# Setup as a side chain, four early loads of x, and the last routed pass with its two chunks overlapped

## The diff under test

Six loads (x of batch 0, two rope tables, the identity, two weights of the first projection) are all that `setup` still waits for. All other loads and the derived tensors become a side chain `late`, at ticks -22 to 14, whose temporaries lie in the ring of probability tiles; the first score matmul waits for its end. The x of batches 1 to 3 is loaded at tick -31 by the same chain. For batch 0 the four-step split of q into bf16 parts is done by VectorE instead of GpSimd. The bias row is split as 11 rows of 128 instead of one row of 1408. In the last routed pass the gate starts 11 ticks after the run, not 6, and the chunks start 9.5 and 13.5 ticks after the gate, each with buffers of its own, as side lists of their own. In all passes the mixing of shared result and x moves from the gate into each chunk.

```diff
+LAST_GATE = 11
+FIRST_TICK = -32
...
 def setup(nc, d, w, al):
...
+    w.x0 = sb("x0", [P, TT, D])
+    first.append((w.x0[:], d.x[0].rearrange("(t p) c -> p t c", p=P)))
+    load("rope_c", [P, T], d.rope_c, needed=first)
+    load("ident", [P, P], d.ident, needed=first)
+    load("a1_wT", [P, 3 * D], d.a1_wT, needed=first)
+    load("rope_s", [P, T], d.rope_s, needed=first)
+    load("a1_swapT", [P, 2 * D], d.a1_swapT, needed=first)
...
             @block.vector
             def _(dve):
...
-                for ring in (w.q_ring, w.k_ring):
-                    v.memset(ring[64:SCORE_ROWS].bitcast(U32), 0)
-                dve.wait_ge(loaded, 16 * n_loads)
-                dve.wait_ge(pool_loaded, 16 * n_pool)
...
+                nc.vector.memset(w.q_ring[64:SCORE_ROWS].bitcast(U32), 0)
+                dve.wait_ge(loaded, 16 * len(first))
+                nc.vector.tensor_scalar(w.a1_wT[:, 0:D], w.a1_wT[:, 0:D], HD ** -0.5, None, ALU.mult)
+                nc.vector.tensor_scalar(w.a1_swapT[:, 0:D], w.a1_swapT[:, 0:D], HD ** -0.5, None, ALU.mult)
...
-    windows = {(0, 0): (-1 - chain_steps(0), 1.0)}
+    windows = {(0, 0): (-1 - chain_steps(0), 1.0), (0, LATE): (-22, 1.0)}
...
-        first = 64 * (r + 1) + LAG + POST_LAG + (6 if R == 3 else 0)
+        first = 64 * (r + 1) + LAG + POST_LAG
+        if R == 3:
+            windows[R, GATE] = (first + LAST_GATE, pace)
+            windows[R, EXPERT0] = (first + LAST_GATE + 9.5, pace)
+            windows[R, EXPERT1] = (first + LAST_GATE + 13.5, pace)
+            routed.append((R, GATE))
+            continue
...
-        return Sides([Interleave([chain(*part) for part in parts]) for parts in (order, routed)])
+        return Sides([Interleave([chain(*part) for part in parts]) for parts in (order, routed, [(0, LATE)], [(3, EXPERT0)], [(3, EXPERT1)])])
...
+        def e_set(R, ch):
+
+            second = R == 3 and ch == 1
...
             def _(sp):
                 def load(s, i):
 
+                    if (s, i) in ((0, 0), (1, 0), (2, 0), (3, 0)):
+                        return
...
+                def late(s, i):
+                    yield -9
+                    for b in range(1, HALF):
+                        sp.dma_start(x[b][:], x_in[0][b]).then_inc(c.x_loaded[b], 16)
+                    for dst, src in late_loads[:n_sp]:
+                        sp.dma_start(dst, src).then_inc(c.late_in, 16)
+                    yield 25.2
+                    sp.wait_ge(c.bilinear, 1)
+                    sp.dma_start(d.mh_scratch, t_mh).then_inc(c.bilinear_out, 16)
...
                 def load_stacks(G):
 
                     r, g = groups[G]
+                    if G == 0:
+                        sp.wait_ge(c.ring_zeroed, 1)
...
+                    if G == 0 and i == 0:
+                        pe.wait_ge(c.late_done, 1)
+                        pe.wait_ge(c.b_in, 16 * NPART)
...
             @block.vector
             def _(dve):
...
+                def late(s, i):
...
+                    yield 0.5
+                    v.memset(w.k_ring[64:SCORE_ROWS].bitcast(U32), 0).then_inc(c.ring_zeroed, 1)
+                    yield 14
+                    dve.wait_ge(c.late_in, 16 * len(late_loads))
+
+                    link(v.tensor_reduce(t_max, t_tw, AX.X, ALU.max))
+                    v.tensor_scalar(t_max, t_max, -2.0, None, ALU.mult).then_inc(c.tmax, 1)
...
+                    yield 36
+                    dve.wait_ge(c.uw_in, 48)
+                    v.tensor_copy(w.uw[0:NHEX, 0:H * NHEX].rearrange("d (e h) -> d h e", h=H),
+                                  t_uw_heads.rearrange("d (h e) -> d h e", h=H)).then_inc(c.late_done, 1)
...
+                    if s == 0:
+                        yield 6
+                        dve.wait_ge(c.qk32, 2)
+                        yield from split(qk32[1][:], rest[1][:], parts[1], c.q_split, 0, c.q_parts, 6)
...
-                    yield 21.9
-                    dve.wait_ge(c.e_gs, 16 * MT * (R + 1))
-                    if R > 0:
-                        dve.wait_ge(c.scattered, 16 * MT * R)
-                    for ch in range(MT):
-                        last = v.scalar_tensor_tensor(out=e_res[:, ch, :], in0=e_shg[:, ch, :], scalar=wt[:, ch, 0:1],
-                                                      in1=e_xg[:, ch, :], op0=ALU.mult, op1=ALU.add)
-                    last.then_inc(c.e_mix, 1)
-
                 def expert(R, ch):
...
+                    yield 15.2
+                    dve.wait_ge(c.e_gs, 16 * MT * (R + 1))
+                    if R > 0:
+                        dve.wait_ge(c.scattered, 16 * MT * R)
+                    v.scalar_tensor_tensor(out=e_res[:, ch, :], in0=e_shg[:, ch, :], scalar=wt[:, ch, 0:1],
+                                           in1=e_xg[:, ch, :], op0=ALU.mult, op1=ALU.add).then_inc(c.e_mix, 1)
```

More of the change, by code:

```diff
@@ L52 @@
 RB, SB = 4, 3
+LAST_GATE = 11
+BIAS_ROWS = 3 + 2 * E * HID // D
+FIRST_TICK = -32
 ALL_TICKS = 1 << 30
@@ L141, in setup, with load @@
     sb = al.sb
-    loads = []
-    def load(name, shape, src, dt=F32):
+    first, rest = [], []
+    def load(name, shape, src, dt=F32, needed=rest):
         t = sb(name, shape, dt)
-        loads.append((t[:], src))
+        needed.append((t[:], src))
         w[name] = t
         return t
-    load("ident", [P, P], d.ident)
+    w.x0 = sb("x0", [P, TT, D])
[5 more added lines that the diff above has]
+    load("a1_swapT", [P, 2 * D], d.a1_swapT, needed=first)
     load("ident_bf", [P, P], d.ident_bf, BF16)
@@ L184, in setup @@
     w.vx = sb("vx", [P, V_RING, TT, H, HD + 1])
-    loads.append((w.k_ring[MAX_ROW:MAX_ROW + 2], d.max_ones))
+    rest.append((w.k_ring[MAX_ROW:MAX_ROW + 2], d.max_ones))
     load("w_r", [P, D], d.W_rT)
@@ L195, in setup @@
     w.ones3 = sb("ones3", [NPART, P], BF16)
[L196 to L199, removed]
+    w.bias3 = sb("bias3", [NPART, BIAS_ROWS * D], BF16)
+    w.a1_bout, w.sb12, w.b2_bout = (w.bias3[:, D * i:D * i + D] for i in range(3))
+    w.eb = [w.bias3[:, 3 * D + E * HID * i:3 * D + E * HID * (i + 1)] for i in range(2)]
     w.avg = sb("avg", [P, P])
@@ L227, in setup @@
[L227 to L239, removed]
@@ L252, in setup @@
[L252 to L263, removed]
-        loaded = tmp.sem("loaded")
@@ L266, in setup @@
[L266 to L277, removed]
@@ L288, in _ @@
             def _(sp):
-                for dst, src in all_loads[0::3]:
+                for dst, src in first[0::2]:
                     sp.dma_start(dst, src).then_inc(loaded, 16)
[L291 to L304, removed]
             @block.scalar
             def _(act):
-                for dst, src in all_loads[1::3]:
+                for dst, src in first[1::2]:
                     act.dma_start(dst, src).then_inc(loaded, 16)
[L310 to L317, removed]
             @block.gpsimd
             def _(pool):
-                nc.gpsimd.memset(w.uw[:], 0.0).then_inc(zeroed, 1)
-                for dst, src in all_loads[2::3]:
-                    pool.dma_start(dst, src).then_inc(pool_loaded, 16)
+                nc.gpsimd.memset(w.eps[:], EPS)
+                nc.gpsimd.memset(w.neg_half[:], -0.5)
+                nc.gpsimd.memset(w.uw[:], 0.0)
                 nc.gpsimd.memset(w.ones[:], 1.0)
@@ L351, in _ @@
             @block.vector
             def _(dve):
-                count = [0]
-                def link(ins):
-                    count[0] += 1
-                    ins.then_inc(chain, 1)
-                    dve.wait_ge(chain, count[0])
-                v = nc.vector
-                for ring in (w.q_ring, w.k_ring):
-                    v.memset(ring[64:SCORE_ROWS].bitcast(U32), 0)
-                dve.wait_ge(loaded, 16 * n_loads)
-                dve.wait_ge(pool_loaded, 16 * n_pool)
-                link(v.tensor_reduce(tmax[:], tw[:], AX.X, ALU.max))
@@ L414, in _ @@
-                for c in range(MT):
-                    link(v.scalar_tensor_tensor(out=same[:, c, :], in0=gl[:], scalar=fl[:, c:c + 1],
-                                                in1=earlier[:, c, :], op0=ALU.is_equal, op1=ALU.mult))
-                link(v.tensor_reduce(dup[:], same[:], AX.X, ALU.max))
-                for half in range(2):
-                    link(v.tensor_tensor(other[:, half], other[:, half], dup[:], ALU.add))
-                link(v.scalar_tensor_tensor(out=fs[:], in0=other[:], scalar=float(B * T), in1=local[:],
-                                            op0=ALU.mult, op1=ALU.add))
@@ L422, in _ @@
-                link(v.tensor_copy(w.scatter_idx[:, 0], fs[:]))
-                for half in range(2):
-                    link(v.scalar_tensor_tensor(out=fs[:, half], in0=other[:, half], scalar=float(B * T), in1=fl[:],
-                                                op0=ALU.mult, op1=ALU.add))
-                v.tensor_copy(w.scatter_idx[:, 1], fs[:])
-                dve.wait_ge(bias_ps, 1)
-                v.tensor_tensor(w.sw3g[HID:HID + 1, :], ps_c[HID:HID + 1, 0:D], sb3[HID:HID + 1, :], ALU.add)
```

(100 more changed lines are left out.)

252 lines of the change are left out of this document (121 added, 131 removed).

## What the kernel has to compute

```python
x = x + attn_a0(ln(x)); x = x + ffn0(ln(x))     # rope, 16 heads of 8
x = x + attn_b0(ln(x)); x = x + ffn0(ln(x))     # tanh scores + bilinear bits, causal
x = x + attn_a1(ln(x)); x = x + moe(ln(x))      # plain softmax, then routed
x = x + attn_b1(ln(x)); x = x + moe(ln(x))      # alibi, causal, then routed

def moe(x):                                     # E = 8 experts, H = 64
    sh = LN(silu(x @ sw1.T + sb1) * (x @ sw2.T + sb2)) * g + b
    shared_out = sh @ sw3.T + sb3
    x_moe = x[index_b, index_t]                 # M = 256 rows
    ... # sigmoid scores, top 1 of 8, softmax of (shared, expert) -> weights
    h1 = einsum('md,ehd->meh', x_moe, ew1) + eb1
    h2 = einsum('md,ehd->meh', x_moe, ew2) + eb2
    z = LN(silu(h1) * h2) * g2 + b2
    out_all = einsum('meh,edh->med', z, ew3) + eb3
    return shared_out.at[index_b, index_t].set(
        shared_out[index_b, index_t] * shared_w + out_all[m, top1] * expert_w)
```

## The kernel as it stood

| | before |
|---|---|
| median of 3 | 2161.46 us |
| profiled execution, its own time | 2163.98 us |
| its span | 2162.2 us |
| granted TensorE clock, mean | 0.933 |
| PE busy | 1815.2 us (84%) |
| DVE busy | 1644.1 us (76%) |
| ACT busy | 1269.0 us (59%) |
| POOL busy | 605.2 us (28%) |

### One profiled run, no edit

One profiled execution on the slowest core, in us unless ns is written; L12 is line 12 of the kernel. 1 busy time (PEld: TensorE's weight loads), 2 busy tenths in 40 slices (PEclk: granted clock), 3 DMA queues, 4 the chain that ended last, 5 costly groups with the idle time before them and its releaser, 6 DMA issues.

```text
span 2162.2 us, 44686 instructions
## 1 busy us (share of the span) xinstructions
PE 1815.2 (84%) x15933; PEld 797.2 (37%) x15933; DVE 1644.1 (76%) x3951; ACT 1269.0 (59%) x2893; POOL 605.2 (28%) x728
## 2 busy tenths in 40 slices
PE   1598888898898889888888898888888888988974
PEld 0133333444333333232333443333334445555542
DVE  5698875888887888787667888887877757777752
ACT  0156667999665555455558998665555435554540
POOL 4233233333221122133333333221212322223112
PEclk9699999999998999999999999998999979999985
DMA  2221233342121212112123432122222212222100
GB/s 56 87 71 49 61 88 98 113 126 78 47 56 51 71 61 65 43 54 60 50 77 103 114 100 69 50 66 64 62 63 80 63 50 82 82 84 69 52 23 12
DMA packets 126387, 148.79 MB, mean 69 GB/s; under 512 B 42853, under 2 KB 102607, under 8 KB 126164
## 3 DMA queue, kind: packets, MB, share of 16 engines
q1 hardware_dynamic: 122980, 142.68, 22.5%
q0 software_dynamic: 1360, 2.43, 0.5%
q10 hardware_dynamic: 1826, 0.83, 0.1%
HBM read 101.65 MB, written 43.71 MB: 67 GB/s over the span
## 4 chain that ended last, share of the span: by engine, by line
PE 44%; DVE 28%; issue 8%; ACT 8%; POOL 5%; DMA 3%; SPq 1%; POOLq 0%; ACTq 0%; DVEq 0%
DVE n_neg_max L1961 13%; PE n_ps_o L1282 12%; PE n_ps_st L806 5%; PE n_ps_max L806 5%; PE n_ps_max L1026 4%; ACT n_probs L1425 3%; PE n_ps_max L803 2%; DVE n_stats L1643 2%; ACT n_probs L1440 2%; PE n_ps_st L803 2%; DVE n_o_t L1996 2%; PE n_ps_max L1239 1%; PE n_ps_max L1080 1%; PE n_ps_max L1016 1%; DVE n_probs L1984 1%
## 5 line engine op out<-in xcount | busy, mean ns | idle before, releaser
L1425 ACT ACTIVATE n_probs<-n_ps_st 128x512 f32<-128x512 f32 (+3 forms) x2048 | 1005.9, 525 | 719.0 <-PE n_ps_st L806 276.0
L1961 DVE TENSOR_REDUCE n_neg_max<-n_ps_max 128x1 f32<-128x512 f32 x1376 | 884.6, 667 | 278.4 <-PE n_ps_max L806 108.3
L806 PE MATMUL n_ps_st<-w_q_ring,w_k_ring 98*128 98x512 bf16 (+7 forms) x1536 | 501.9, 336 | 15.4 <-ACT n_probs L1425 14.3
L1282 PE MATMUL n_ps_o<-n_probs,w_vx 128*9 128x512 f32 (+3 forms) x4096 | 441.7, 539 | 2.0 <-DVE n_o_t L1996 1.3
L806 PE MATMUL n_ps_max<-w_k_ring,w_q_ring 96*128 96x512 bf16 (+3 forms) x1024 | 347.6, 357 | 57.4 <-DVE n_neg_max L1961 27.0
L1984 DVE SCALAR_TENSOR_TENSOR n_probs<-n_probs,w_alpha,n_ps_max 128x256 f32<-128x256 f32 (+3 forms) x512 | 265.8, 538 | 77.4 <-ACT n_probs L1425 41.3
L1440 ACT ACTIVATE n_probs<-n_probs 128x256 f32<-128x256 f32 (+3 forms) x512 | 254.4, 499 | 3.1 <-DVE n_probs L1984 2.7
L1472 POOL TENSOR_TENSOR n_ve<-n_mv,w_eps 128x4 f32<-128x4 f32 x80 | 16.0, 200 | 817.6 <-DVE n_mv L1648 676.3
L803 PE MATMUL n_ps_max<-w_k_ring,w_q_ring 96*32 96x512 bf16 x2048 | 216.8, 402 | 22.8 <-DVE n_neg_max L1961 10.5
L803 PE MATMUL n_ps_st<-w_q_ring,w_k_ring 98*32 98x512 bf16 x2048 | 213.4, 399 | 0.2
L806 PEld LDWEIGHTS n_ps_st<-w_q_ring,w_k_ring 98*128 98x128 bf16 (+1 forms) x1536 | 152.8, 100 | 155.4 <-ACT n_probs L1425 64.8
(11 more groups left out here) (287 smaller groups left out, 2198.2 us busy)
## 6 DMA issues: line engine op xcount, KB each, us to landing
w_q_ring<-q_scratch SPq DMA_DIRECT2D x384, 96.0 KB
w_k_ring<-k_scratch SPq DMA_DIRECT2D x96, 288.0 KB
n_hq_ring<-u_scratch SPq DMA_DIRECT2D x96, 156.0 KB
k_scratch<-n_k_parts SPq DMA_DIRECT2D x32, 384.0 KB, 3.8
q_scratch<-n_q_parts SPq DMA_DIRECT2D x32, 384.0 KB, 3.2
w_k_ring<-k_scratch SPq DMA_DIRECT2D x96, 96.0 KB
u_scratch<-n_k_parts SPq DMA_DIRECT2D x8, 288.0 KB
u_scratch<-n_k_parts SPq DMA_DIRECT2D x24, 96.0 KB
```

What stands on the lines that cost most here:

```text
L806: return nc.tensor.matmul(out, stack[:, j, P * t:P * t + P], moving, start=True, stop=stop)
L1282: last = nc.tensor.matmul(ps_o[32 * j:32 * j + HD + 1, q0:T], vx[:, r % V_RING, k, GH * g + j, :], probs[(16 * G + GH * k + j) % P_RING][: ...
L1425: return nc.scalar.activation(probs[e % P_RING][:, 0:n], ps_st[:, e % SB, 0:n], function)
L1961: v.tensor_reduce(neg_max[:, n % 2, qt, heads[0]:heads[-1] + 1], ps_max[:, r % RB, 0:keys * len(heads)].rearrange("p (j k) -> p j k", k=keys),
```

## On the chip

Faster: a run takes 2.2% less time than it did.

| | before | after |
|---|---|---|
| median (4 runs each) | 2161.55 us | 2112.81 us |
| lowest to highest | 2158.81 to 2172.2 | 2107.51 to 2118.41 |
| ratio of the two, 95% interval | | 0.9775 (0.9752 to 0.9798) |
| profiled execution, its own time | 2163.98 us | 2107.51 us |
| its span | 2162.2 us | 2105.7 us |

The change saves 48.7 us. The profiled execution of after is the quickest of its four, so its span (56.5 us shorter) overstates the gain.

A forecast was written before the change was run, and what follows sets the result against it. The prediction took the middle 2,000 us as bound by TensorE and VectorE in turn, and both ends as serial. Start 26 us plus end 22 us made 48 us off 2161.5, about 2113 us, range 2097 to 2134.

The forecast's parts named there:

- The forecast for it was 26 us: Start of the kernel: 28 us earlier, less a charge of 5, plus 3, summed to 26 us saved.
- First statistics 28 us earlier: Start: batch 0 needs six loads, estimated in at 10 to 13 us, so its first statistics move forward about 28 us.
- A charge of 5 us for the setup arithmetic: Start: 18.7 us of setup before VectorE's first max reductions, partly filling 14.3 us of idle time, costs 5 us.
- 3 us for the missing wait for x of batch 1: Start: the wait of 3.7 us for batch 1's x goes, as it is loaded long ahead; counted as 3.
- The forecast was 22 us: Tail, last routed pass: 12 to 13 us from less trailing plus 9 from starting early, 22 us saved in sum.
- the second chunk was to trail by 5 us instead of 17.8: Tail: chunks side by side share GpSimd, PE and VectorE; the second trails by an estimated 5 us, saving 12 to 13.
- both chunks start ahead of the end of the gate: Tail: chunks start before the gate ends; up to 12 us open, 9 counted because the last shared-expert pass competes for engines.
- The room of 12 us: Tail: chunk input is there 29.8 us before the first result, a chunk needs 17.8, so up to 12 us are open.
- no change between the two ends: Middle: the 2,000 us bound by TensorE and VectorE in turn keep their work; little of the gain is given back.
- The strongest way to the other side: All 32 runs: VectorE's new queue order and moved mixing stall each 2 us, 64 us, about 2177; slower by over 1%: 0.02.

## Afterwards

### Why the prediction was right, and which step of it failed

The prediction was 2113 us (2097 to 2134); 2112.81 us was measured. The time was hit, but one step of the sum failed, and it was luck that the errors cancelled.

The main cause is the start. Before, batch 0 could ask for its x only when all loads and all setup arithmetic had ended; after, it needs six loads. Its first statistics moved from 40.6 to 9.8 us, and those of batch 1 from 76.3 to 45.5, 30.8 us earlier. With the new setup and the early loads alone, and the last routed pass as before, the kernel took 2132.0 us against 2163.1 (ratio 0.9843, 0.9807 to 0.988). The forecast for it was 26 us, and 30.8 came. It had three terms:

- First statistics 28 us earlier: it was 30.8, because the six loads were in at 6.6 us and not at 10 to 13.
- A charge of 5 us for the setup arithmetic that now stands in front of the first max reductions: the way from the first statistics to the first max reduction became 3.7 us longer. Of these 2.5 are this arithmetic; 1.1 are a later first product, for ScalarE issued twelve loads ahead of its first copy, which came 2.7 us later for it. The arithmetic takes 11.7 us there instead of 18.7: three VectorE instructions that stood beside long GpSimd ones take 5.6 us less, two weight scalings of 1.3 us together moved ahead of the first statistics, and a copy of 0.2 us moved behind. The rest fell into time in which VectorE had waited.
- 3 us for the missing wait for x of batch 1: it was 3.7, as the trace before had it.

The second gain is the tail, the last routed pass with its two chunks of rows side by side. With that part alone the kernel took 2148.9 us against 2160.3 (ratio 0.9941, 0.9918 to 0.9964). The forecast was 22 us; 12.0 came in the trace. One of its two steps held: the second chunk was to trail by 5 us instead of 17.8, and it trails by 4.6, which is worth 13.2 us. The step that failed is the other one, that both chunks start ahead of the end of the gate (the scores that route the rows) and that this is worth 9 us more. Instead of 9 us gained it was 1.2 us lost. The first chunk's matmuls do start 3.7 us earlier after the last statistics, and GpSimd's first step of it, the deviation from the mean, 5.0 us earlier; but GpSimd's last step of it, the product with the coefficients, starts at the same time as before, and its result comes 1.2 us later. What ate it is the order in the engines' queues: the second chunk's steps stand between the first one's on VectorE and GpSimd, so that the way from deviation to product takes 10.4 us instead of 5.4, and the fetch of the shared rows stands behind both. With the second chunk moved out of the way the first result came 4.2 us earlier; with the fetch moved ahead in GpSimd's queue both results came 1.6 us earlier (one execution each). Even without the second chunk beside it the first result was only 3.0 us earlier than before the change, so the 9 us were not there to be had by this schedule. The room of 12 us that I took from the end of the chunks' input was too large as well, as that input itself came 2.8 us later (15.1 us after the last statistics instead of 12.3).

I forecast no change between the two ends. The instruction counts and VectorE's busy time there (1589 and 1587 us) say so too, and neither part alone shortened it (2026.3 us with the tail alone, 2023.0 and 2019.4 with the start alone, 2019.8 before). Yet it was 13.6 us shorter in the profiled pair, and four executions of the changed kernel ran at a mean clock of 0.939 to 0.946, where seventeen of before ran at 0.930 to 0.944. The two ends give 30.8 + 12.0 = 42.8 us; the other 5.9 of the measured 48.7 go with the clock. What raised it is not settled: chance is not told apart from an effect of the two parts together, for the middle was 2006.2 to 2014.7 us in four traces of kernels with both parts and 2019.4 to 2026.3 in four without. The start gave 4.8 us more than forecast and the clock 5.9, the tail 10.0 less, and so the total looked exact.

The strongest way to the other side, a stall of 2 us in each of the 32 runs by the new mixing and queue order, did not occur: with the routed part alone the kernel was 11.4 us faster than before, and no trace had a middle more than 6.5 us longer.

### What to carry to other kernels

Look at the first instruction that truly works on the data, and list what it needs; loads and arithmetic that it does not need can move into the idle time behind it, here 25 us of arithmetic and late requests and 6 us of loads. Here two chains put side by side on in-order queues gained what the second one no longer trailed, and nothing of what the first could start earlier: price the first chain with the second one's instructions between its own. And before crediting a middle stretch with a gain, lay the spans of several executions beside their granted clocks.

### What the runs showed of the hardware

- One program's span follows its mean granted clock closely: 2167.3 us at 0.930 and 2147.2 at 0.944, same kernel, same chip. In the trace before, the granted clock stands at 1.00 in the first 40.6 us, in which TensorE is busy for 1 us; it falls to 0.50 while TensorE is idle between 53.4 and 67.7 us, so that the stretch from 40.6 to 76.3 us has 0.75. The middle, with TensorE busy 88% of the time, has 0.95, and the tail, busy 42%, has 0.53, near the lower level of 1.2 GHz. The Trainium skill, page TensorE: Matmul & The Clock Gate, section Part 1: The HAM clock gate, says that the array is throttled by default and that activity releases it. Middle and tail agree; the start does not, where the trace has 1.00 before TensorE did any work.
- VectorE's small instructions can last as long as a GpSimd instruction beside them; the traces show it, and no run varied it alone. In setup before, from the timeline:

```profile
17.72 2.84 POOL L334 TENSOR_TENSOR setup_t_b_rest<-setup_t_b_row,setup_t_b_parts 1x1408 f32<-1x1408 f32 x1
17.77 2.86 DVE L376 TENSOR_SCALAR w_sw3g<-setup_t_sw3T,setup_t_s_g 64x128 f32<-64x128 f32 x1
```

  and the same scaling after, beside GpSimd's pass over 11 rows of 128 (0.42 us):

```profile
29.77 0.42 POOL L1393 TENSOR_TENSOR w_probs<-w_probs 11x128 bf16<-11x128 f32 x1
29.84 0.43 DVE L1622 TENSOR_SCALAR w_sw3g<-w_probs 64x128 f32<-64x128 f32 x1
```

  The Trainium skill, page GPSIMD Engine Reference, section 1. Specifications, says that the two engines share their SBUF interfaces; the 2.86 against 0.43 us agree with it.
- Requests for transfers take an engine's queue. ScalarE issued twelve side-chain loads from 9.79 to 16.16 us, and only then loaded its table (1.28 us) and copied the first transposed x at 17.49, 7.7 us after the first statistics instead of 5.0 before. TensorE had finished that transpose at 14.7.
